# Adaptive-norm attention and FFN layer on eight cores: the V products in the attention period that uses them, and sheared scores copied into head order

**Profile.** How to read it: one execution, slowest core, us unless ns; L and a number is a source line. 1 busy time by engine, 2 the same in 40 slices (tenths; PEclk the granted TensorE clock), 3 DMA queues, 4 the chain that set the end, 5 groups by cost and what they waited for, 6 DMA issues and landing times.

```text
span 667.3 us, 9918 instructions; the slowest of 8 cores (660.1 to 667.3 us)
## 1 busy us (share of the span) xinstructions
PE 543.8 (81%) x3136; PEld 315.6 (47%) x3136; DVE 387.9 (58%) x734; ACT 307.0 (46%) x460; POOL 54.8 (8%) x83
## 2 busy tenths in 40 slices
PE   0238599658788979999997999488967999898997
PEld 0223355336545646666654665244424454443552
DVE  4864643455835655496936558513349494957573
ACT  2008546215644746373545565565233544344631
POOL 2100100100100020001200110000010101010000
PEclk9999699797879989899998999789997999898999
DMA  7999929956437866763771188112453325241221
GB/s 232 319 307 332 300 92 298 300 151 206 126 110 201 258 149 207 239 207 123 198 255 45 38 259 283 52 63 92 143 137 130 108 100 138 87 93 51 62 96 35
DMA packets 44834, 110.47 MB, mean 166 GB/s; under 512 B 18704, under 2 KB 19152, under 8 KB 44784
## 3 DMA queue, kind: packets, MB, share of 16 engines
q1 hardware_dynamic: 42736, 104.64, 50.4%
q0 software_dynamic: 2048, 5.21, 3.0%
HBM read 88.58 MB, written 17.81 MB: 159 GB/s over the span
## 4 chain that ended last, share of the span: by engine, by line
PE 50%; DVE 23%; issue 8%; ACT 8%; DMA 7%; SPq 1%; DVEq 1%; POOL 1%; ACTq 0%; POOLq 0%
PE PD L286 11%; PE PD L366 9%; PE PD L296 8%; PE PA L336 4%; DVE q L693 3%; DVE k L703 3%; ACT h L929 3%; PE PA L494 2%; PE PD L494 2%; DMA mir<-bds 2%; DVE st L713 2%; DVE bst L517 2%; PE PD L377 2%; PE PD L265 2%; DVE bst L518 2%
## 5 line engine op out<-in xcount | busy, mean ns | idle before, releaser
L286 PE MATMUL PD<-h,wt 128*128 128x420 bf16 (+2 forms) x520 | 102.5, 350 | 8.1 <-ACT bds L871 6.9
L296 PE MATMUL PD<-wt,h 128*120 128x512 bf16 (+1 forms) x320 | 77.1, 398 | 6.3 <-ACT bds L871 6.3
L286 PEld LDWEIGHTS PD<-h,wt 128*128 128x128 bf16 x520 | 51.3, 102 | 49.4 <-issue 13.9
L366 PE MATMUL PD<-wt,av 128*128 128x512 bf16 (+1 forms) x272 | 66.2, 401 | 0.0
L1007 POOL TENSOR_TENSOR mv<-mv,c_nh 128x1 f32<-128x1 f32 (+1 forms) x34 | 29.4, 864 | 434.1 <-DVE mv L522 434.1
L296 PEld LDWEIGHTS PD<-wt,h 128*120 128x120 bf16 (+1 forms) x320 | 42.9, 138 | 34.3 <-issue 11.5
L658 DVE TENSOR_TENSOR xc<-PD,xc 128x512 f32<-128x512 f32 (+1 forms) x34 | 23.4, 690 | 61.4 <-PE PD L366 55.3
L846 ACT CAST wt<-st 128x1024 bf16<-128x1024 f32 x32 | 33.3, 1056 | 34.5 <-DMA st<-wq 34.5
L856 ACT ACTIVATE q<-PD,c_q 128x408 bf16<-128x408 f32 (+1 forms) x35 | 20.7, 609 | 52.7 <-PE PD L286 49.5
L336 PE MATMUL PA<-c_id,shx 112*120 112x108 bf16 (+1 forms) x160 | 44.7, 375 | 0.0
L336 PEld LDWEIGHTS PA<-c_id,shx 112*120 112x120 bf16 (+1 forms) x160 | 43.0, 290 | 0.9
(11 more groups left out here) (145 smaller groups left out, 890.5 us busy)
## 6 DMA issues: line engine op xcount, KB each, us to landing
st<-wmod SPq DMA_DIRECT2D x36, 512.0 KB, 6.1
xc<-x_in SPq DMA_DIRECT2D x17, 512.0 KB, 5.8
x2d<-xc SPq DMA_DIRECT2D x16, 512.0 KB, 3.4
out<-st SPq DMA_DIRECT2D x16, 512.0 KB, 2.8
xt<-x_in SPq DMA_DIRECT2D x15, 512.0 KB, 7.7
wt<-wmod SPq DMA_DIRECT2D x12, 512.0 KB, 15.9
st<-wk SPq DMA_DIRECT2D x12, 512.0 KB, 8.8
st<-wv SPq DMA_DIRECT2D x12, 512.0 KB, 7.0
```

What stands on the lines that cost most here:

```text
L286: m = t.matmul(out=ps[:, 0:n], lhsT=w[:, 1024 * ct + 128 * ot:1024 * ct + 128 * ot + 128], rhs=hb[b % 3][:, CW * ct + lo:CW * ct + lo + n] ...
L296: mm = t.matmul(out=ps[0:m, 0:512], lhsT=hb[b % 3][:, CW * ct + g0:CW * ct + g0 + m], rhs=wt[2][:, 1024 * ct + 512 * hf:1024 * ct + 512 * ...
L366: m = t.matmul(out=ps[0:r, 0:512], lhsT=avt[tl % 3][:, 128 * h:128 * h + r], rhs=wt[3][:, 1024 * h + 512 * hf:1024 * h + 512 * hf + 512], ...
```

**Old kernel.**

| what | before |
|---|---|
| time, median of 2 runs (lowest to highest) | 669.86 us (668.46 to 671.27) |
| the profiled execution's own time / its span on the slowest core | 669.41 us / 667.3 us |
| TensorE matmuls busy | 543.8 us (81%) |
| TensorE weight loads busy (overlap the matmuls) | 315.6 us (47%) |
| VectorE busy | 387.9 us (58%) |
| ScalarE busy | 307.0 us (46%) |
| mean granted TensorE clock, eight cores | 0.934 to 0.953 of full |
| chain that ended last: TensorE, VectorE, ScalarE, DMA | 50%, 23%, 8%, 7% |

**Computes.**

```python
sa, ca, ga, sb, cb, gb = (silu(c) @ wmod) in six parts      # ga, gb: sign kept, size at least 0.25
h = layernorm(x) * (1 + ca) + sa
q, k, v = h @ Wq.T, h @ Wk.T, h @ Wv.T                       # 8 heads of 128
q = q * (Q_SCALE * softplus(per_dim_scale));  k = k * K_SCALE
# blocks of 12 queries, each sees 24 keys (12 before its own block and its own)
ac = einsum('bnchd,bnkhd->bhnck', q_blocked, k_ctx)
bd = rel_shift(einsum('bnchd,phd->bhncp', q_blocked, pos @ Wrel.T))   # 25 relative positions
attn = softmax(tanh((ac + bd) / 50) * 50)
x = x + ga * (einsum(attn, v_ctx) @ Wpost.T)
h = layernorm(x) * (1 + cb) + sb
xr, xk = mixes of h and h shifted by one row (mu_r, mu_k)
x = x + gb * sigmoid(xr @ W_r.T) * (square(relu(xk @ W_k.T)) @ W_v.T)
```

**Modification.** V of a block is no longer made one period ahead but in the block's own period, a group's two halves ahead of the group's values (three `vt` buffers in place of five). Every period has one regular table with a group each six slots. The sheared relative scores get a VectorE copy (`unshuffle`) into `shc`, in head order and 128 wide per head with zeros behind; the key buffers are padded to 440 columns a head, and both weight operands of the score product are now contiguous slices of 128 columns. In the start, `wrel` is loaded ahead of `wv`, the relative scores of the first block stand between the q products of the second, four of the first block's q evictions go to VectorE, and the `ga` gate moves into the first period, as do four k products of the second block and the V products of the first. There are three `bds` buffers (were two), two `shx` (were three) and four `avt` (were three). The FFN's first block uses other buffers for its h, mix and squared activations.

```diff
+KB = 440
-STAGE = [("ca", "mod"), ("sa", "mod"), ("wq", "cast"), ("wk", "cast"), ("wv", "cast"), ("wrel", "cast"),
+STAGE = [("ca", "mod"), ("sa", "mod"), ("wq", "cast"), ("wk", "cast"), ("wrel", "cast"), ("wv", "cast"),
...
-SC_AT = [{4: 0, 8: 1, 12: 2, 16: 3}] + [{0: 0, 5: 1, 10: 2, 15: 3}] * 4
-DA_AT = [{7: 0, 11: 1, 15: 2, 19: 3}] + [{3: 0, 8: 1, 13: 2, 18: 3}] * 4
-BD_AT = [{5: 0, 9: 1, 13: 2, 17: 3}] + [{9: 0, 10: 1, 11: 2, 12: 3}] * 3 + [{}]
...
+NSLOT = 24
+SC_AT = {24 * b + 6 * gi: 4 * b + gi for b in range(5) for gi in range(4)}
+DA_AT = {s + 4: gn for s, gn in SC_AT.items()}
+MASK_AT = {s + 2: gn for s, gn in SC_AT.items()}
+NORM_AT = {s + 3: gn for s, gn in DA_AT.items()}
+BD_AT = {24 * b + 12 + 2 * gi: 4 * b + 4 + gi for b in range(4) for gi in range(4)}
+SHEAR_AT = {24 * b + (18, 20, 25, 29)[gi]: 4 * b + 4 + gi for b in range(4) for gi in range(4)}
+SHEAR_AT.update({1: 2, 5: 3})
...
+STG_AT = {8 + i: [("ga", i)] for i in range(8)}
+STG_AT.update({18 + i: [("wpost", 2 * i), ("wpost", 2 * i + 1)] for i in range(4)})
...
-def unit_of(b, s):
-    if b == 0:
-        i = {0: 0, 6: 1, 8: 2, 10: 3, 12: 4, 14: 5, 16: 6, 18: 7}.get(s)
-        return None if i is None else ("v", 1, i)
-    if b < 4:
-        return ("qkv"[s // 8], b + 1, s % 8)
-    return ("k2", 0, s // 3) if s % 3 == 1 else None
+def units_at(g):
+    b, s = divmod(g, NSLOT)
+    if b < 5 and s % 6 in (1, 2):
+        return [("v", b, 2 * (s // 6) + s % 6 - 1)]
+    if b == 0 and s % 6 == 3:
+        return [("k", 1, 4 + s // 6)]
+    if 0 < b < 4:
+        return [("qk"[s // 12], b + 1, 4 * (s // 6 % 2) + (0, 0, 0, 1, 2, 3)[s % 6])]
+    if b == 4 and s in (5, 9, 11, 15, 17, 21, 23):
+        i = (5, 9, 11, 15, 17, 21, 23).index(s)
+        return [("k2", 0, i)] + ([("k2", 0, 7)] if i == 6 else [])
+    return []
...
-    kb = [sb(f"k{i}", 8 * CW, BF16) for i in range(2)]
-    vt = [sb(f"vt{i}", 1024, BF16) for i in range(5)]
-    avt = [sb(f"av{i}", 1024, BF16) for i in range(3)]
+    kb = [sb(f"k{i}", 8 * KB, BF16) for i in range(2)]
+    vt = [sb(f"vt{i}", 1024, BF16) for i in range(3)]
+    avt = [sb(f"av{i}", 1024, BF16) for i in range(4)]
...
-    shx = [sb(f"shx{i}", H * KW, BF16) for i in range(3)]
-    bds = [sb(f"bds{i}", H * P, BF16) for i in range(2)]
+    shx = [sb(f"shx{i}", H * KW, BF16) for i in range(2)]
+    shc = [sb(f"shc{i}", 1024, BF16) for i in range(2)]
+    bds = [sb(f"bds{i}", H * P, BF16) for i in range(3)]
...
         def scores(gn):
             b, gi, g0, nq = GRP[gn]
-            kn = nq + 12
-            sc, q, k, x = PA[3 * gn % 2], qb[b % 2], kb[b % 2], shx[gn % 3]
+            sc, q, k, x = PA[3 * gn % 2], qb[b % 2], kb[b % 2], shc[gn % 2]
             t.wait_ge(d_k, 8 * b + 8)
-            t.wait_ge(s_sh[gn % 3], 16 * (gn // 3 + 1))
+            t.wait_ge(d_sk, gn + 1)
             if gn:
                 t.wait_ge(a_ln, gn)
             for h in range(H):
-                o = sc[0:kn, 512 * (h // 4) + nq * (h % 4):512 * (h // 4) + nq * (h % 4) + nq]
-                t.matmul(out=o, lhsT=k[:, CW * h + g0:CW * h + g0 + kn],
+                o = sc[:, 512 * (h // 4) + nq * (h % 4):512 * (h // 4) + nq * (h % 4) + nq]
+                t.matmul(out=o, lhsT=k[:, KB * h + g0:KB * h + g0 + 128],
                          rhs=q[:, CW * h + g0:CW * h + g0 + nq], start=True, stop=False)
-                m = t.matmul(out=o, lhsT=x[0:112, :].rearrange("q (k h) -> q h k", h=H)[:, h, 0:kn],
+                m = t.matmul(out=o, lhsT=x[0:112, 128 * h:128 * h + 128],
                              rhs=cID[0:112, 0:nq], start=False, stop=True)
             m.then_inc(p_sc, 1)
...
+        relk()
         for i in range(8):
             qk_unit("q", 1, i)
-        for i in range(8):
+            if i < 4:
+                bd(i)
+        for i in range(4):
             qk_unit("k", 1, i)
-        relk()
-        v_unit(0, 0)
-        for gn in range(4):
-            bd(gn)
-        for i in range(1, 8):
-            v_unit(0, i)
-        gate(0, "ga")
...
+        def unshuffle(gn):
+            v.wait_ge(s_sh[gn % 2], 16 * (gn // 2 + 1))
+            if gn >= 2:
+                v.wait_ge(p_sc, gn - 1)
+            v.tensor_copy(out=shc[gn % 2][0:112, :].rearrange("q (h k) -> q h k", h=H)[:, :, 0:KW],
+                          in_=shx[gn % 2][0:112, :].rearrange("q (k h) -> q h k", h=H)).then_inc(d_sk, 1)
...
+            if g in MASK_AT:
+                mask(MASK_AT[g])
+            if g + 3 in SC_AT:
+                unshuffle(SC_AT[g + 3])
+            if g in NORM_AT:
+                normalise(NORM_AT[g])
...
-            if gn >= 2:
-                a.wait_ge(s_ma[(gn - 2) % 4], 16 * ((gn - 2) // 4 + 1))
-            a.copy(out=bds[gn % 2][0:112, :], in_=BANK[("bd", gn)][0:112, 0:200]).then_inc(a_bd, 1)
+            if gn >= 3:
+                a.wait_ge(s_ma[(gn - 3) % 4], 16 * ((gn - 3) // 4 + 1))
+            a.copy(out=bds[gn % 3][0:112, :], in_=BANK[("bd", gn)][0:112, 0:200]).then_inc(a_bd, 1)
```

**Forecast.** TensorE was taken to bound the attention stretch. Gains of 20 (score product), 10 (third buffer, spread products) and 4 us (earlier start) less 8 for the copy made about 26 us off 669.9: 643 us, range 620 to 664.

**Outcome.** The kernel now needs 4.9% less time.

The changed kernel takes 636.55 us (median of 11 runs, 632.45 to 647.9) against 669.15 us before (median of 10). The ratio is 0.9512, 95% interval 0.9486 to 0.9538: 32.7 us less by the ratio. On the chip of the first four experiments one die often ran at a lower clock than the other; those runs are left out, so their ratios rest on two or three runs each and have wide intervals, and beside a ratio stands, where it helps, the median span of the slowest core of those dies whose four cores all had a clock of at least 0.925 (here called undisturbed dies).

The account below looks back on a forecast made before the run.

Parts of the forecast that it names:

- The score product as a saving of about 20 us of TensorE time: Attention scores: sixteen matmuls at the value product's pace, about 1.0 us a group for 2.0, saving some 20 us over twenty groups.
- A charge of 5 to 10 us for the copy and the waits around it: VectorE: copies of 0.7 to 1.6 us, 14 to 32 us in all, ahead of masks and normalisations; 5 to 10 us charged.
- Contiguous and 128 wide as the cure: Score product weights, 108 or 120 wide and one strided: made contiguous and 128 wide, they should reach the value product's pace.
- The third eviction buffer and the spread products, put at 10 us: Relative scores: a third buffer and spread products take most of TensorE's 13.2 us lost behind evictions; 10 us in the sum.
- The earlier start, put at 4 us: Start: gate loads and eight V units moved out, winning about half of TensorE's 7.5 us idle before the first attention period.
- That the copy and the gate in the first period would make waits of 30 us: Other side: VectorE delays each group's mask and normalisation by over 1.5 us; 30 us of waits eat the gain, 674 us.

Follow-up runs that it names:

- the first four experiments: Changed kernel with old score product, 0.9699; kernel before with new product, 0.990; changed kernel with narrow contiguous weights, 0.953; with strided 128-wide weights, no copy, 0.9447.

**Why the prediction was right.**

The time was forecast as 643 us with a range of 620 to 664, and measured as 636.55 us. The sum was 26 us of gain (which gives 643.9 us) and came out as 32.7 us. The direction and the net worth of the score product were understood; that the whole came so near is in part luck, since of the other terms one is too low, one is only partly borne out, and some 8 us of the gain have no named cause. The terms, one by one:

- **The score product as a saving of about 20 us of TensorE time: right.** The twenty groups went from 40.7 to 17.3 us by the distances of their matmuls' starts, 23.4 us.
- **A charge of 5 to 10 us for the copy and the waits around it: right in size, and half right in its reason.** With the old score product put back into the changed kernel the ratio to the kernel before was 0.970, and 0.951 with the new one: the new product is worth 12.5 us of time, so some 11 us of the 23.4 did not arrive. The copy itself (1.02 us each; forecast 0.7 to 1.6, where the upper end took two products of 768 elements together for 608 and should have been 1.3) accounts for about 4 us of that, with intervals that overlap: with strided but 128-wide weights and no copy the kernel took 632.5 us. The rest came back as TensorE waiting for other things. Up to the first product of the FFN with W_r (the first r product, where the attention stretch ends) its idle time was 83.6 us with the old product, 94.7 us with the new one and 90.5 us with the new one without the copy (means of eight cores); on the slowest core the waits for layer norms are 11.2, 15.9 and 15.1 us.
- **Contiguous and 128 wide as the cure: right, but more than was needed.** Loads of the relative part took 298 ns strided and narrow, 133 ns contiguous and narrow, 143 ns strided and 128 wide, 98 ns with both. Either half of the cure brought a group from 1.9 to 2.1 us to 0.8 or 0.9 us.
- **The third eviction buffer and the spread products, put at 10 us: the waits went, their worth is only partly shown.** TensorE's 13.2 us of waits behind the evictions of the relative scores are 0.6 us in the changed kernel. But the buffer could not do this alone: the kernel before with a third buffer and nothing else was 2.7 us faster (ratio 0.996), and 8.6 of 11.9 us of these waits stayed (means of eight cores). What removing the rest brought was not measured.
- **The earlier start, put at 4 us: too small.** Putting the gate's loads and sums back ahead of the first period cost 9.2 us (ratio 0.965 against 0.951). In the kernel before, the gate's chain on VectorE (sums done at 135.4 us, a wait for TensorE's gate products until 140.1 us, gate done at 145.7 us, then the first layer norm of the periods) held the transposes until 149.8 us, and the first scores stood behind them in TensorE's order.
- **That the copy and the gate in the first period would make waits of 30 us: did not happen.** TensorE's idle time up to the first r product fell, from 100.8 to 95.2 us, and its waits for masks from 16.5 to 4.6 us.

So the main cause is in two parts, and the larger is the new order of the work, which the prediction put at 14 us against 12 us net for the score product. With the score product left as it was, the new order is worth about 20 us (ratio 0.970, interval 0.959 to 0.980): with TensorE's busy time up to the first r product nearly unchanged (1.6 us less), its idle time there fell from 100.8 to 86.1 us. The new score product adds about 12.5 us, of 23.4 us saved on TensorE. Put into the old order instead, it is worth 7 to 10 us, so that the order is the larger part either way. The gate's place is shown to be worth 9.2 us in the changed kernel, and the third buffer 2.7 us in the old order; if both hold in the new order with the old product, some 8 us of the 20 us are left. What makes them, V in its own period, the even six-slot spacing of groups (waits for masks are 3.9 us in the new order with the old product), spreading the relative scores, the fourth avt buffer, or the evictions moved to VectorE, was not taken apart.

A page of the Trainium skill bears on the weights: "TensorE: Matmul & The Clock Gate", section "Weight-path perf modes — Fast Weight Load (FWL) and DoubleRow", has a fast load that comes on by itself when there are 128 weights that are not FP32, for weights "packed or strided" with a step of up to 1,024 elements between columns. This case's traces agree: at a step of 8 elements a load took 298 ns with 108 or 120 columns and 143 ns with 128. The Trainium skill's page "SBUF — State Buffer", section "Door 1: The DMA port swizzle (why `[64,N]` ≈ `[32,N]`)", says that accesses that cross into a new 16-byte line pay a penalty. The narrow loads agree, with 298 ns at a step of 8 bf16 elements (16 bytes) and 133 ns contiguous, and the wide ones show a smaller one, 143 against 98 ns. That either mechanism is the one at work no trace here shows: the rows give durations alone.

**What to carry to other kernels.**

Where small matmuls follow each other, read the distance of their starts, and look at the shape and the step of the weights: here a strided load of 108 or 120 columns made a pair take 0.25 us, and padding it to 128 columns in place cured nearly all of it without any copy. One more buffer is not the end of the waits behind it until a run with it says so: of some 12 us of waits the third buffer alone took 3.3 us, and 2.7 us of time. A side chain (here the gate of a weight, done at 145.7 us, where the gated weight is first used at 190.9 us) that stands in an engine's program order ahead of the first step of a pipeline delays the whole pipeline; move it behind, and read the gain where the moved work is done, not at the pipeline's start.

**What the runs showed of the hardware.**

Unexpected was that stride and width cost only together: per weight load 298 ns strided and narrower than 128 columns, 133 ns narrow alone, 143 ns strided alone, 98 ns with neither, and per group of sixteen matmuls 1.9 to 2.1, 0.8 to 0.9 and 0.7 to 0.8 us. The VectorE copy of 960 bf16 elements a partition with a step of 8 on its input took 1.02 us, 1.06 ns an element; the mask product, on 768 elements a partition that lie side by side, took 0.55 us, 0.72 ns an element.
